# Ten instead of eight of the loop's 32 state products with C go by turning on TensorE

## The edit

Before, unit n was turned where n % 4 == 1: states 1, 5, 9 and 13 of each half. Now it is turned where its state is 1, 4, 7, 10 or 13, so units 1, 4, 7, 10, 13, 17, 20, 23, 26 and 29 of a batch. The counts that engines wait for follow from the list.

```diff
+TURNED = (1, 4, 7, 10, 13)
...
         def turned(n):
 
-            return n % 4 == 1
+            return n % NS in TURNED
+
+        def turned_before(n):
+
+            return n // NS * len(TURNED) + sum(s < n % NS for s in TURNED)
...
-            sp.wait_ge(S("c_ps"), B * UNITS0 * 3 // 4)
+            sp.wait_ge(S("c_ps"), B * UNITS0 - turned_before(B * UNITS0))
...
-                    act.wait_ge(S("c_ps"), UNITS0 * b * 3 // 4)
+                    act.wait_ge(S("c_ps"), UNITS0 * b - turned_before(UNITS0 * b))
...
-                        act.wait_ge(S("turned_ps"), n // 4 * 2 + k // 4 + 1)
+                        act.wait_ge(S("turned_ps"), 2 * turned_before(n) + k // 4 + 1)
...
-                dve.wait_ge(S("c_ps"), n + 1 - (n + 2) // 4)
+                dve.wait_ge(S("c_ps"), n + 1 - turned_before(n))
```

## What the kernel has to compute

```python
def step(h, inp):
    x_t, b_t, c_t, dt_t = inp
    dA = jnp.exp(dt_t[..., None] * A)
    h = dA * h + dt_t[..., None] * b_t[:, None, :] * x_t[..., None]
    y_t = jnp.einsum('bds,bs->bd', h, c_t)
    return (h, y_t)
h0 = jnp.zeros((B, D_INNER, D_STATE), dtype=x.dtype)
...
_, ys = lax.scan(step, h0, (tm(xc), tm(Bp), tm(Cp), tm(dt)))
```

## Baseline

| what | value |
|---|---|
| time, median of 3 runs | 1741.87 us (1739.86 to 1742.65) |
| the profiled execution's own time | 1742.24 us |
| its span | 1740.4 us |
| busy, PE / DVE / ACT / POOL | 81% / 79% / 58% / 40% |
| the scans (L1137), 128 of them | from 72.8 to 612.5 us |
| idle of DVE before the scans | 13.6 us |
| idle of DVE before the products with C (L1144) | 5.3 us |

### Profiler output for the unedited kernel

How to read it: one execution, slowest core, us unless ns; L and a number is a source line. 1 busy time by engine, 2 the same in 40 slices (tenths; PEclk the granted TensorE clock), 3 DMA queues, 4 the chain that set the end, 5 groups by cost and what they waited for, 6 DMA issues and landing times.

```text
span 1740.4 us, 21211 instructions
## 1 busy us (share of the span) xinstructions
PE 1401.5 (81%) x7736; PEld 581.0 (33%) x7736; DVE 1369.0 (79%) x2233; ACT 1004.5 (58%) x1255; POOL 697.6 (40%) x425
## 2 busy tenths in 40 slices
PE   4778778957958865668898888888999989899866
PEld 2534444434434434222222232322333232333211
DVE  7599789889979988997888866878777878778611
ACT  4355655665576551005766757666656766566786
POOL 0399359858529822003412235322255322221220
PEclk9699889989989996558989989999999999999988
DMA  8353455244225414000312113121213211210120
GB/s 250 113 171 137 127 179 177 76 138 169 86 73 171 145 40 146 1 20 2 104 32 40 15 22 100 29 44 32 44 13 98 50 25 32 43 32 9 20 62 24
DMA packets 76259, 134.54 MB, mean 77 GB/s; under 512 B 10806, under 2 KB 44598, under 8 KB 76054
## 3 DMA queue, kind: packets, MB, share of 16 engines
q1 hardware_dynamic: 61564, 116.41, 21.5%
q0 software_dynamic: 14592, 16.79, 5.3%
HBM read 107.35 MB, written 32.11 MB: 80 GB/s over the span
## 4 chain that ended last, share of the span: by engine, by line
PE 37%; DVE 29%; issue 14%; ACT 13%; POOL 5%; DMA 2%; SPq 0%; POOLq 0%; DVEq 0%; ACTq 0%
DVE top L1477 11%; PE ps L1994 10%; PE ps L1972 6%; ACT big L978 6%; DVE h_ring L1137 5%; PE ps L1982 4%; POOL h_ring L501 4%; PE ps L2043 4%; PE ps L2053 3%; DVE hc_ring L1144 3%; PE ps L1824 2%; DVE places L1457 2%; PE ps L1716 1%; PE ps L1707 1%; ACT hc_ring L857 1%
## 5 line engine op out<-in xcount | busy, mean ns | idle before, releaser
L1477 DVE TENSOR_REDUCE top<-ps 128x1 f32<-128x512 f32 x1024 | 646.2, 683 | 189.0 <-PE ps L1972 185.6
L978 ACT ACTIVATE big<-ps 128x1024 f32<-128x1024 f32 x512 | 493.6, 1027 | 321.9 <-PE ps L1982 320.2
L501 POOL TENSOR_TENSOR h_ring<-dtx,b_ring 128x1024 f32<-128x1024 f32 x128 | 305.1, 2400 | 199.4 <-DVE dt_ L1190 88.0
L1972 PE MATMUL ps<-k_op,q_op 48*128 48x512 bf16 x1024 | 279.0, 413 | 79.9 <-DVE top L1477 73.2
L1137 DVE TENSOR_TENSOR_SCAN h_ring<-ps,h_ring 128x1024 f32<-128x1024 f32 x128 | 289.4, 2278 | 13.6 <-ACT ps L705 6.9
L1994 PE MATMUL ps<-big,v_grp 128*32 128x512 f32 x2048 | 289.5, 639 | 4.7 <-ACT o_T L986 4.0
L636 POOL DMA_INDIRECT acc_dram<-y_out,row x64 | 100.7, 1574 | 421.8 <-DVE y_out L1523 381.9
L1982 PE MATMUL ps<-q_op,k_op 51*128 51x512 bf16 x1024 | 206.5, 402 | 53.9 <-ACT big L978 38.6
L1972 PEld LDWEIGHTS ps<-k_op,q_op 48*128 48x128 bf16 x1024 | 66.2, 94 | 395.9 <-DVE top L1477 324.9
L705 ACT ACTIVATE ps<-dt_,a_neg 128x1024 f32<-128x1024 f32 x128 | 143.1, 1128 | 94.5 <-DVE h_ring L1137 92.1
L1716 PE MATMUL ps<-hc_ring,ident 128*128 128x512 f32 x384 | 185.8, 608 | 0.0
(11 more groups left out here) (238 smaller groups left out, 1638.0 us busy)
## 6 DMA issues: line engine op xcount, KB each, us to landing
b_ring<-b_dram SPq DMA_DIRECT2D x128, 512.0 KB, 3.9
q_op<-ops_dram SPq DMA_DIRECT2D x32, 192.0 KB, 3.6
k_op<-ops_dram SPq DMA_DIRECT2D x32, 192.0 KB, 4.5
ops_dram<-qk_parts SPq DMA_DIRECT2D x7, 768.0 KB, 3.6
w<-in_w POOLq DMA_DIRECT2D x16, 256.0 KB, 3.8
ops_dram<-qk_parts SPq DMA_DIRECT2D x7, 512.0 KB, 4.5
x_all<-in_x SPq DMA_DIRECT2D x4, 512.0 KB, 6.6
xn_all<-slots_dram SPq DMA_DIRECT2D x4, 512.0 KB, 6.1
```

What stands on the lines that cost most here:

```text
L501: nc.gpsimd.tensor_tensor(h_sb[i], dtx[:, h], b_sb[i], ALU.mult).then_inc(S("bx_ready"), 1)
L978: A(big[r % 2][:, 2 * pair:2 * pair + 2].rearrange("p j c -> p (j c)"), banks(bank, 2), ACT.Exp, scale=HD ** -0.5).then_inc(S("exp_done"), 1)
L1477: V.tensor_reduce(top2[:, c, h * NBLK + k:h * NBLK + k + 1], b_, AX_X, ALU.max).then_inc(S("top_done"), 1)
L1972: M(bank("top_done", n + 1), q_op[r, o, k * P:(k + 1) * P], k_op[r, o, cols[c]], start=True, stop=True).then_inc(S("s_ps"), 1)
```

## Expected

VectorE was taken to set the pace in the loop over the states. Second halves +6.4 us, first halves -4.4 us and GpSimd waits 0.7 us gave 1741.9 + 2.7 = 1744.6 us, range 1739.5 to 1749 us.

## Measured

Change in run time: +0.22%.

The changed kernel takes 1744.73 us (median of 15 runs, 1742.87 to 1746.58), the kernel before 1740.74 us in the same comparison (15 runs): ratio 1.0022, 95% interval 1.0015 to 1.0030. It is slower by 4 us.

A forecast was written before the change was run, and what follows sets the result against it.

The forecast's parts named there:

- The size of what is removed: Loop over states: each half has one product of 1.11 us fewer, 8.9 us at most over eight halves.
- Nothing more in the way of a turned unit's scaling, away from z: First half of each batch: scaling takes ScalarE 2.18 us while VectorE runs two scans; -4.4 us over four batches.
- Idle before scan 22: First z, second half: with product 20 gone, VectorE idles 1.0 us until the decay ends near 442.2.
- Idle before product 21: After the first z: state 20's scaling starts behind the decay, so C of state 21 comes 0.7 us late.
- Idle around the second z: At state 24, product 23 is gone from the gap, so scan 26 waits about 1.0 us.
- The second halves: The two z projections of each batch's second half make it slower, +6.4 us in four batches.
- the net of +1.6 us a batch: Second half of each batch: 2.7 us of idling at the z projections against 1.1 us saved.
- the small term for waits for GpSimd's inputs: First halves where GpSimd also scatters and gathers: waits take back some of the gain, say 0.7 us.
- The first halves: First halves of four batches: -4.4 us, of which some, say 0.7 us, goes to waits for GpSimd's inputs.
- The forecast sum of +2.7 us: Whole kernel: +6.4 - 4.4 = +2.0 us, plus 0.7 us of GpSimd waits, added to 1741.9 us.
- A change within 0.2%: Whole kernel's time: chance 0.48, against 0.37 for slower and 0.15 for faster by over 0.2%.
- The rival that the prediction named: Waits at z cost only slack, later states catch up, all eight products return: 1733 us; faster by over 0.2% given 0.15.

## Review

### Why the prediction was right in its outcome, and where its terms were off

The main cause, shown by moving one thing each way: the change makes VectorE idle around the two z projections of every batch's second half for 2.66 us more than before, where the product that it takes away there is worth 1.11 us. With the two projections made after units 22 and 28 instead of 20 and 24, and all ten units turned, the kernel took 1736.12 us, 8.6 us less than the changed kernel; in the old kernel, with its eight turned units, projections made just behind turned units took it from 1740.82 to 1750.80 us.

- **The size of what is removed: right.** The prediction took 1.11 us for a product from start to start and three products for four scans (the page before has 96 and 128), 8.9 us for eight. VectorE's busy time in products fell by 9.2 us (114.8 to 105.6), its records overlapping a little.
- **Nothing more in the way of a turned unit's scaling, away from z: right.** A unit's eight scalings take ScalarE 2.15 to 2.18 us while VectorE runs two scans in 4.46 us, and with five instead of four such units in the first halves alone the kernel was 4.9 us faster (1735.88 us, ratio 0.9972, 0.9960 to 0.9983), 3.4 us of it in the first halves of its trace. After the change the profile does put 0.74 us before scan 10 of the third batch down to ScalarE. But the decay of unit 10 had ended at 400.44 us, GpSimd's input of unit 10 at 402.58, and the scan began at 402.68: it is a wait for GpSimd.
- **Idle before scan 22, 1.0 us forecast: 0.97 us.** The decay of unit 22 needs the banks that z and its copy hold; the product of unit 20 used to cover that.
- **Idle before product 21, 0.7 us forecast: 0.46 us.** C of unit 21 waits for the scaling of unit 20, which stands behind that decay in ScalarE's order. ScalarE began that scaling 0.09 us before VectorE began scan 22 (440.15 against 440.24), and from there to product 21 it was 2.85 us (443.00) for the 3.0 us of the forecast.
- **Idle around the second z, 1.0 us forecast: 0.67 + 0.55 = 1.22 us.** It falls on two places, not one: C of unit 24 is queued behind z in TensorE, and so product 24 waits too, before scan 26 waits for its decay. One reason that it is longer than forecast is that z itself starts about 0.4 us late, behind TensorE's adding of product 22.
- **The second halves, +6.4 us forecast: +7.2 us in the trace** (186.4 to 193.6 us), with +5.4 us in the time when only the second halves had the new list (1746.26 us). The waits together were 2.66 us for a forecast of 2.7 us; what the net of +1.6 us a batch left out is the overlap: an instruction that follows without a wait starts about 0.08 us before the record of the one ahead ends (a scan's record is 2.28 us, the next start 2.20 us behind it), and each of the four that now wait loses that, 0.3 us a batch.
- **The step that failed is the small term for waits for GpSimd's inputs, 0.7 us.** The first halves gave 2.4 us, not 3.7 (2.7 us without TensorE's slow clock at their start, which the last section tells of). In batch 0, where GpSimd also issues scatters, the half took 50.51 us before and 50.54 us after: nothing at all was gained, as VectorE reached its scans sooner and waited there for GpSimd's input (1.28 us before scan 12, which was 0.16 us before the change). In batch 1, where GpSimd also issues gathers, one wait for GpSimd grew from 0.21 to 1.23 us. Those two batches give back about 1.1 + 0.7 us, against the 0.7 us forecast. Over the first halves of batches 0 to 3 such waits were 1.6, 0.8, 0.4 and 0.5 us before and 2.6, 1.8, 0.7 and 0.3 us after, 2.1 us more in all.

Batch 0 of the changed kernel, in the timeline around scans 11 and 12:

```profile
105.56 2.29 DVE L1142 TENSOR_TENSOR_SCAN h_ring<-ps,h_ring 128x1024 f32<-128x1024 f32 x1 [0.16 <-POOL h_ring L506]
105.63 1.01 POOL L518 DMA_INDIRECT slots_dram<-xn_all,slot_row  x1 [0.17 <-DVE hc_ring L1149]
...
106.67 4.65 POOL L506 TENSOR_TENSOR h_ring<-dtx,b_ring 128x1024 f32<-128x1024 f32 x2
...
109.13 2.29 DVE L1142 TENSOR_TENSOR_SCAN h_ring<-ps,h_ring 128x1024 f32<-128x1024 f32 x1 [1.28 <-POOL h_ring L506]
```

GpSimd is idle for no more than 0.17 us at a time here: a scatter of 1.01 us, then the inputs of two units, and scan 12 starts when the first of these is done.

The forecast sum of +2.7 us stands against +4.0 us measured, and +3.6 us from the first to the last scan of the traces: 0.8 us more lost in the second halves, 1.3 us less gained in the first halves, and 1.2 us that came back between the batches, a term that the forecast put at nothing. The median of before was 1.1 us lower in the comparison (1740.74 us) than the one forecast from (1741.87 us), so that 1744.6 us met 1744.73 us partly by luck. A change within 0.2% was forecast as the likeliest, with 0.48, and slower by over 0.2% with 0.37; the measured ratio of 1.0022 lies just beyond that line, and its interval, 1.0015 to 1.0030, on both sides of it.

The rival that the prediction named, that the waits at z cost only the slack they find and all eight products come back, is refuted by the same trace: there was no slack, and nothing after z caught up (each second half is 48.39 us against 46.44 to 46.86 us before).

The Trainium skill, Perfetto Trace Analysis, section Optimizing Scalar/DVE Operations, says that with VectorE saturated, moving some work to ScalarE may make sense. The runs agree for the first halves and show the condition on it: VectorE must not be on its way to a wait for something else, as at z, where the same move lost 1.8 us a batch.

### What to carry to other kernels

Work that sits on the busiest engine can also be the cover of a chain on other engines that ends exactly when it does: before moving it away, look at each place for what the next instruction waits for and how much slack that has. A saving per instance, multiplied by the count, holds only for the instances whose next wait has room; here two of the ten turned units of each batch decided the sign. Where such a chain (a projection in borrowed banks) can be put anywhere in the loop, its place and the offloaded units must be chosen together.

### What the runs showed that was not expected

**TensorE's clock at the start of each batch moves the time by a microsecond.** In every kernel product 2 waits for its C, for 0.42 to 1.60 us. In the second batch alone it is 1.59 us before, 1.55 us after, and 0.42 us with z after units 22 and 28, with the same instructions ahead of it in the batch. TensorE stood idle for 5.6 us (before) and 7.0 us (z moved) in the two cases below until it turned unit 1. The windows of the kernel before at this place (third batch; the columns are the stretch, its length, each engine's busy time and count, and after them the granted clock):

```profile
378.50:380.50 2.00, 1.92 (x9) 1.92 (x10) 2.00 (x2) 0.77 (x4) 2.00 (x2) 0.50 0.59 227
380.50:383.50 3.00, 3.00 (x5) 1.01 (x4) 2.41 (x2) 3.00 (x8) 2.04 (x2) 0.55 0.78 233
383.50:386.00 2.50, 2.50 (x21) 2.22 (x20) 1.87 (x2) 0.56 (x1) 1.48 (x2) 1.00 0.34 100
```

and of the kernel with z at 22 and 28 (second batch):

```profile
231.40:233.20 1.80, 1.75 (x8) 1.76 (x9) 1.80 (x1) 0.57 (x4) 1.67 (x1) 0.50 0.79 316
233.20:235.50 2.30, 2.30 (x5) 0.96 (x5) 2.30 (x2) 2.30 (x8) 1.21 (x2) 0.73 0.23 87
```

The granted clock is 0.50 (1.2 of 2.4 GHz) when the work starts again, the eight blocks take 1.97 us instead of 1.09 us, and the four matmuls behind them, 1.88 us at full clock, took 3.32 us in the first and 2.50 us in the second kernel, depending on when the clock rose; product 2 waited 1.22 and 0.42 us. It is so in all 24 batches of the six profiles: the blocks take 1.97 us each time, the four matmuls 2.50 to 3.62 us, and the wait is longest where they are slowest. Summed over four batches this wait was 4.6 us before, 4.9 after, 3.8 with the new list in the first halves alone and 3.2 with z moved. With it taken out, the first halves' gain is 2.7, 2.6 and 2.4 us in the three kernels with five turned units there: the same change gives the same gain, and the extra microsecond was the clock.

**Between the first two batches** the times differ by 1.6 us: 58.88 and 58.70 us in the two kernels with the old list, 57.26 to 57.30 us in the four with a new one. The wait of VectorE that ends with the load of the experts' biases was 3.9 us before and 2.3 us after. From its issue to its landing that load took 7.5 and 7.3 us in the two kernels with the old list, and 5.6 to 5.9 us in the four with a new one. Each is one profile, and no run was made to find why the load is slower; it is left open. It is a part of why the new list in the first halves alone came to -4.9 us where the loop's own part is about -2.6 us. With the change as made, the three times between batches changed by -1.6, -0.6 and +1.0 us, -1.2 us in all.

**VectorE and GpSimd side by side.** The Trainium skill, SBUF — State Buffer, section Summary: rules for kernel authors, says that a VectorE instruction with two SBUF inputs and a GpSimd instruction that reads SBUF block each other. The traces agree in what they show: beside the scans and products, which read one input from PSUM, GpSimd's product takes 2.36 us (median of 128, before and after alike), and the only ones above 2.5 us, at 3.20 to 3.34 us, are the first two inputs of the second, third and fourth batches, where VectorE combines two SBUF tiles. There, after the change, GpSimd's 3.22 us from 210.76 us overlap a VectorE instruction on two SBUF tiles that started at 210.53, and its 3.34 us from 213.93 overlap the next such one, which takes 3.27 us from 211.78. So the faster pace of the loop did not slow GpSimd's instructions; it only reached them sooner.
